# Group sort on one core: comparisons, masks, bases and products made one to three batches ahead

## The edit

In block0, the ring of hits grows from two buffers to four, and each comparison is issued three batches ahead of its product while counting and one batch ahead while ranking. A group's base (a scan and a subtraction) is made near the end of the group before it, at step 40 of 48, rather than at its step 0. VectorE's product of rank and hit moves from the fourth step of a batch to its second, the reduction from the fifth to the fourth, and TensorE's closing product from the fifth to the sixth. In sage1 the high one-hot and the mask are made one quad ahead, the first ones before the loop, and the four products of a quad are issued two before each of two tiles, where they were four before one. Buffers grow by one group or quad so that the last step ahead reads something.

```diff
+RING = 4
+PER_SLOT = BATCHES // RING
...
+                order.count_first(dve)
...
+                sort.spread_first(dve)
...
+        self.hits = sb("hits", [P, RING, BT, NT], BF16)
...
-    def hit(self, dve, tiles, k, used):
-
-        dve.wait_ge(self.hit_used[k], used)
-        keys = self.m.src_high[:, bass.ds(tiles, BT)].rearrange("p (t a) -> p t a", a=1).to_broadcast([P, BT, NT])
+    def hit(self, dve, group, i, used):
+
+        k = i % RING
+        if used is not None:
+            dve.wait_ge(self.hit_used[k], used)
+        keys = self.m.src_high[:, bass.ds(group * GT + i * BT, BT)].rearrange("p (t a) -> p t a", a=1).to_broadcast([P, BT, NT])
         blocks = self.m.iota[:, 0:NT].rearrange("p (a b) -> p a b", a=1).to_broadcast([P, BT, NT])
         self.nc.vector.tensor_tensor(self.hits[:, k], keys, blocks, ALU.is_equal).then_inc(self.hit_ready[k], 1)
 
+    def count_first(self, dve):
+        for i in range(RING - 1):
+            self.hit(dve, 0, i, None)
+
     def count(self, dve, g, i):
-        self.hit(dve, g * GT + i * BT, i % 2, g * (BATCHES // 2) + i // 2)
+        ahead, j = divmod(i + RING - 1, BATCHES)
+        self.hit(dve, g + ahead, j, (g + ahead) * PER_SLOT + j // RING)
...
-        pe.wait_ge(self.hit_ready[k], g * (BATCHES // 2) + i // 2 + 1)
+        pe.wait_ge(self.hit_ready[k], g * PER_SLOT + i // RING + 1)
...
+        self.hit(dve, 0, 0, G * PER_SLOT)
+        self.find_base(link, 0)
+
+    def find_base(self, link, n):
+        nc = self.nc
+        values = self.counts[:, bass.ds(n, 1)].rearrange("p a b j -> p (a b j)")
+        flat = lambda t: t.rearrange("p b j -> p (b j)")
+        link(nc.vector.tensor_tensor_scan(flat(self.upto[:]), self.m.ones[:, 0:1].to_broadcast([P, NT * BT]), values, 0.0, ALU.mult, ALU.add))
+        nc.vector.scalar_tensor_tensor(self.base[:].rearrange("p j b -> p b j"), self.upto[:], 1.0, values.rearrange("p (b j) -> p b j", b=NT),
+                                       ALU.add, ALU.subtract).then_inc(self.base_ready, 1)
...
-        k, half = i % 2, BATCHES // 2
+        k = i % RING
         link = LoopChain(dve, self.steps, n, 6)
         if role == 0:
-            self.hit(dve, n * GT + i * BT, k, n * half + i // 2 + G * half)
-        if s == 0:
-            values = self.counts[:, bass.ds(n, 1)].rearrange("p a b j -> p (a b j)")
-            flat = lambda t: t.rearrange("p b j -> p (b j)")
+            ahead, j = divmod(i + 1, BATCHES)
+            self.hit(dve, n + ahead, j, (n + ahead) * PER_SLOT + j // RING + G * PER_SLOT)
+        if s == 2:
             link.n = 0
-            link(nc.vector.tensor_tensor_scan(flat(self.upto[:]), m.ones[:, 0:1].to_broadcast([P, NT * BT]), values, 0.0, ALU.mult, ALU.add))
-            stt(self.base[:].rearrange("p j b -> p b j"), self.upto[:], 1.0, values.rearrange("p (b j) -> p b j", b=NT), ALU.add,
-                ALU.subtract).then_inc(self.base_ready, 1)
...
+        if s == 40:
             link.n = 5
-            link(tt(m.chunk_of[:, bass.ds(n * CHUNKS, CHUNKS)], self.moved[:], self.place[:], ALU.add))
-        if role == 3:
+            self.find_base(link, n + 1)
+        if role == 1:
             dve.wait_ge(self.ranked, n * BATCHES + i + 1)
             ranks = self.ps_rank[:, 0:BT * NT].rearrange("p (j b) -> p j b", b=NT)
             tt(self.picked[:], ranks, self.hits[:, k], ALU.mult).then_inc(self.picked_ready, 1)
-        if role == 4:
+        if role == 3:
             dve.wait_ge(self.picked_ready, n * BATCHES + i + 1)
             nc.vector.tensor_reduce(self.slot[:, bass.ds(n * GT + i * BT, BT)], self.picked[:], AX.X, ALU.add)
...
+            unused = 1 if k < RING - 1 else 0
+            pe.wait_ge(self.hit_ready[k], n * PER_SLOT + i // RING + 1 + G * PER_SLOT + unused)
             nc.tensor.matmul(out, self.before[:], hits, start=False, stop=True, skip_group_check=True).then_inc(self.ranked, 1)
-        if role == 4:
+        if role == 5:
             pe.wait_ge(self.picked_ready, n * BATCHES + i + 1)
             nc.tensor.matmul(out, self.rest[:], hits, start=False, stop=True, skip_group_check=True).then_inc(self.hit_used[k], 1)
...
-    def spread(self, dve, n, s):
-
-        nc, tt = self.nc, self.nc.vector.tensor_tensor
-        q, role = divmod(s, QU)
-        k, quads = q % 2, GT // QU
-        tiles = bass.ds(n * GT + q * QU, QU)
+    def spread_first(self, dve):
+        self.hots(0, 0)
+        dve.wait_ge(self.hots_ready, 1)
+        self.mask(0, 0)
+
+    def hots(self, n, q):
+        k, tiles = q % 2, bass.ds(n * GT + q * QU, QU)
         key = lambda t, width: t[:, tiles].rearrange("p (t a) -> p t a", a=1).to_broadcast([P, QU, width])
         places = lambda width: self.m.iota[:, 0:width].rearrange("p (a w) -> p a w", a=1).to_broadcast([P, QU, width])
+        self.nc.vector.tensor_tensor(self.high_hot[:, k], places(SPAN), key(self.high, SPAN), ALU.is_equal).then_inc(self.hots_ready, 1)
+
+    def mask(self, n, q):
+        k, tiles = q % 2, bass.ds(n * GT + q * QU, QU)
+        hot = self.high_hot[:, k].rearrange("p t (h a) -> p t h a", a=1).to_broadcast([P, QU, SPAN, REC])
+        rows = self.records[:, tiles].rearrange("p t (a k) -> p t a k", a=1).to_broadcast([P, QU, SPAN, REC])
+        self.nc.vector.tensor_tensor(self.masked[:, k], hot, rows, ALU.mult).then_inc(self.ready[k], 1)
+
+    def spread(self, dve, n, s):
+
+        q, role = divmod(s, QU)
+        quads = GT // QU
+        ahead, j = divmod(q + 1, quads)
         if role == 0:
-            dve.wait_ge(self.used[k], n * (quads // 2) + q // 2)
-            tt(self.high_hot[:, k], places(SPAN), key(self.high, SPAN), ALU.is_equal).then_inc(self.hots_ready, 1)
+            dve.wait_ge(self.used[(q + 1) % 2], n * (quads // 2) + (q + 1) // 2)
+            self.hots(n + ahead, j)
         if role == 1:
-            dve.wait_ge(self.hots_ready, n * quads + q + 1)
-            hot = self.high_hot[:, k].rearrange("p t (h a) -> p t h a", a=1).to_broadcast([P, QU, SPAN, REC])
-            rows = self.records[:, tiles].rearrange("p t (a k) -> p t a k", a=1).to_broadcast([P, QU, SPAN, REC])
-            tt(self.masked[:, k], hot, rows, ALU.mult).then_inc(self.ready[k], 1)
+            dve.wait_ge(self.hots_ready, n * quads + q + 2)
+            self.mask(n + ahead, j)
...
-        if role == 3:
-            if q == 0:
-                pe.wait_ge(self.kept, n)
-            pe.wait_ge(self.low_ready[k], n * (quads // 2) + q // 2 + 1)
-            pe.wait_ge(self.ready[k], n * (quads // 2) + q // 2 + 1)
-            for t in range(QU):
+        if role >= 2:
+            if role == 2:
+                if q == 0:
+                    pe.wait_ge(self.kept, n)
+                pe.wait_ge(self.low_ready[k], n * (quads // 2) + q // 2 + 1)
+                pe.wait_ge(self.ready[k], n * (quads // 2) + q // 2 + 1)
+            for t in (2 * role - 4, 2 * role - 3):
                 last = self.nc.tensor.matmul(self.ps[:, 0:SPAN * REC], self.low_hot[:, k, t], self.masked[:, k, t].rearrange("p h k -> p (h k)"),
                                              start=(q == 0 and t == 0), stop=(q == quads - 1 and t == QU - 1), skip_group_check=True)
-            last.then_inc(self.used[k], 1)
+            if role == 3:
+                last.then_inc(self.used[k], 1)
```

More of the change, by code:

```diff
@@ L573, in __init__ @@
         self.nc, self.m = nc, m
-        self.hits = sb("hits", [P, 2, BT, NT], BF16)
+        self.hits = sb("hits", [P, RING, BT, NT], BF16)
         self.ones, self.before, self.rest = (sb(n, [P, P], BF16) for n in ("ones_b", "before_b", "rest_b"))
-        self.counts = m.inv_degree[:, 0:G * NT * BT].rearrange("p (g b j) -> p g b j", g=G, b=NT)
+        self.counts = m.inv_degree[:, 0:(G + 1) * NT * BT].rearrange("p (g b j) -> p g b j", g=G + 1, b=NT)
         self.in_group, self.chunks, self.first = (sb(n, [P, G, NT]) for n in ("in_group", "chunks", "first"))
@@ L584, in __init__ @@
         self.ps_count, self.ps_rank = pb("ps_count", [P, 512]), pb("ps_rank", [P, 512])
-        self.hit_ready, self.hit_used = ([sem(f"{n}{k}") for k in range(2)] for n in ("hit_ready", "hit_used"))
+        self.hit_ready, self.hit_used = ([sem(f"{n}{k}") for k in range(RING)] for n in ("hit_ready", "hit_used"))
         self.constants, self.counted, self.counts_kept, self.base_ready, self.based, self.ranked, self.picked_ready, self.steps, self.placed = sem(
@@ L594, in prepare @@
         nc.vector.tensor_scalar(self.rest[:], m.before[:], -1.0, 1.0, ALU.mult, ALU.add).then_inc(self.constants, 1)
+        nc.vector.memset(self.counts[:, G], 0.0)
         for g in range(G):
@@ L598, in prepare @@
         link(nc.vector.tensor_scalar(self.place[:], m.iota[:, 0:CHUNKS], self.moved[:, 0:1], None, ALU.add))
-    def hit(self, dve, tiles, k, used):
-        dve.wait_ge(self.hit_used[k], used)
-        keys = self.m.src_high[:, bass.ds(tiles, BT)].rearrange("p (t a) -> p t a", a=1).to_broadcast([P, BT, NT])
+    def hit(self, dve, group, i, used):
```

(62 more changed lines are left out.)

## The program it belongs to

```python
# layer 0
msg = feat[src]
h_sum = jax.ops.segment_sum(msg, dst, num_segments=n)      # and the degree, the same with ones
# layer 1, its first aggregation (and again on x1)
agg = segment_sum(x[src], dst) / max(count, 1)
x1 = relu(agg @ Wl + x @ Wr + b)
# layer 2 sums by the other end of the edge
sums = jax.ops.segment_sum(msgs, row, num_segments=n_nodes)   # row is src
```

## Baseline

| what | measured |
|---|---|
| time, median of 3 runs | 9911.22 us (9910.22 to 9911.27) |
| profiled execution | 9897.54 us, its span 9895.7 us |
| busy over the span | PE 68%, DVE 52%, ACT 16%, POOL 64% |
| block0, counting, 48 to 384 us | PE 217.44, DVE 177.38, POOL 183.73 us busy; PE clock 0.53 |
| block0, ranking, 384 to 716 us | PE 178.56, DVE 212.97, POOL 203.71 us busy; PE clock 0.72 |
| block0, ranking, 716 to 1375 us | PE 389.25, DVE 416.31, POOL 417.16 us busy; PE clock 0.69 |
| sage1, 1449 to 2917 us | PE 917.16, DVE 694.12, ACT 412.97, POOL 866.55 us busy; PE clock 0.76 |
| sage2, 2995 to 4029 us | PE 809.23, DVE 535.70, POOL 781.24 us busy; PE clock 0.65 |
| gat, 4820 to 5859 us | PE 889.45, DVE 809.96, POOL 779.78 us busy; PE clock 1.00 |

### Profiler output for the unedited kernel

The page is one execution under the profiler, slowest core; times in us unless marked ns, Lnnn a source line. Parts: engine busy times, 40 slices in busy tenths (PEclk is TensorE's granted clock), DMA queues, the critical chain, the costliest instruction groups (busy, mean ns, idle before and its releaser), DMA issues. The chain is left out here.

```text
span 9895.7 us, 145564 instructions
## 1 busy us (share of the span) xinstructions
PE 6712.1 (68%) x32219; PEld 5224.0 (53%) x32219; DVE 5183.3 (52%) x17174; ACT 1567.6 (16%) x3639; POOL 6316.1 (64%) x6901
## 2 busy tenths in 40 slices
PE   5655556666666877896488886666666667876665
PEld 4444544444455666554477764444455556744443
DVE  5566664444445555368677754444522225744445
ACT  0000012222220000175000010000222225720000
POOL 5566645656567777730677746777477776737775
PEclk5577767777786666855799995555787778975555
DMA  2111121111113333300477762222577766532211
GB/s 74 37 43 43 45 58 38 38 37 38 37 53 109 105 105 105 106 23 8 129 222 221 222 185 64 53 53 53 114 191 192 191 192 138 148 126 53 53 53 53
DMA packets 651439, 941.57 MB, mean 95 GB/s; under 512 B 253820, under 2 KB 427892, under 8 KB 650812
## 3 DMA queue, kind: packets, MB, share of 16 engines
q0 software_dynamic: 252288, 606.77, 22.7%
q1 hardware_dynamic: 299360, 328.15, 10.6%
q10 hardware_dynamic: 99548, 4.42, 0.9%
HBM read 794.65 MB, written 144.18 MB: 95 GB/s over the span
## 5 line engine op out<-in xcount | busy, mean ns | idle before, releaser
L390 POOL DMA_INDIRECT sage_message<-t_x,all_src x832 | 877.3, 1054 | 662.4 <-PE sage_windows L542 368.8
L390 POOL DMA_INDIRECT block_message<-in_x,all_src x832 | 816.0, 981 | 536.4 <-PE block_windows L545 283.3
L390 POOL DMA_INDIRECT block_message<-t_rel,all_src x832 | 786.0, 945 | 428.3 <-issue 253.2
L2191 POOL DMA_INDIRECT eh_message<-t_q,all_position x896 | 846.3, 944 | 287.1 <-issue 271.4
L390 POOL DMA_INDIRECT rgcn_message<-t_rel,all_src x832 | 785.7, 944 | 358.9 <-issue 253.2
L542 PE MATMUL sage_window<-sage_hot,sage_message 128*128 128x128 f32 x3328 | 809.2, 398 | 249.3 <-DMA sage_message<-t_s,all_src 111.1
L542 PE MATMUL gat_window<-gat_hot,gat_message 128*128 128x128 f32 x6656 | 843.5, 280 | 175.5 <-DVE gat_hot L402 89.3
L390 POOL DMA_INDIRECT gat_message<-t_h,all_src x832 | 791.2, 951 | 261.9 <-issue 252.5
L390 POOL DMA_INDIRECT sage_message<-t_s,all_src x832 | 786.8, 946 | 259.4 <-issue 253.1
L816 PE MATMUL sage_ps_sort<-first_acc,sage_sort_low_hot 128*128 128x272 f32 x1664 | 640.6, 549 | 438.1 <-DVE first_acc L794 438.1
L542 PE MATMUL block_window<-block_hot,block_message 128*128 128x128 f32 x1664 | 639.1, 488 | 408.2 <-DMA block_message<-t_rel,all_src 329.4
(11 more groups left out here) (476 smaller groups left out, 13457.2 us busy)
## 6 DMA issues: line engine op xcount, KB each, us to landing
eh_window<-t_p SPq DMA_DIRECT2D x896, 64.0 KB
t_hidden<-eh_hidden SPq DMA_DIRECT2D x112, 512.0 KB, 3.0
sc_rows<-t_hidden SPq DMA_DIRECT2D x112, 512.0 KB, 3.5
eh_low_rows<-t_low SPq DMA_DIRECT2D x112, 256.0 KB
t_rel<-n_h SPq DMA_DIRECT2D x49, 512.0 KB, 2.6
eh_message<-t_q,all_position POOLq DMA_INDIRECT x896
block_message<-in_x,all_src POOLq DMA_INDIRECT x832, 2.5
sage_message<-t_x,all_src POOLq DMA_INDIRECT x832, 2.5
```

The lines of the kernel that those rows point to most:

```text
L390: pool.indirect_dma_start(message[u][:], None, table, bass.IndirectOffsetOnAxis(ap=index[:, it * U + u:it * U + u + 1], axis=0)).then_inc( ...
L2191: pool.indirect_dma_start(message[:, u, :], None, m.t_q, bass.IndirectOffsetOnAxis(ap=m.dst[:, it * U + u:it * U + u + 1], axis=0)).then_i ...
```

## Measured

The edit saved 5.6% of the run time.

The changed kernel takes 9355.49 us (median of 8 runs, 9349.83 to 9358.58), the kernel before 9911.25 us beside it (8 runs, 9879.54 to 9925.92). The ratio is 0.944, with a 95% interval of 0.943 to 0.9451: 556 us less. The profiled execution's span is 9351.3 us, against 9895.7 us before.

A forecast was written before the change was run, and what follows sets the result against it. Gathers were to set the pace once TensorE's waits went: a 652.1 us ceiling from GpSimd's waits, less about 170 us (some 40 for masks, the rest unevenness), leaves 480 us, so 9430 us, 8 chances in 10 for 9320 to 9580.

The forecast's parts named there:

- What bounds the stretch: Sage1 and block0: TensorE waits for VectorE's products, GpSimd waits for TensorE to free a half; afterwards the gathers set the pace.
- All five waits of TensorE: Mask 438.1 us in sage1; block0 hits 83.9 counting, 113.4 ranking, product 102.1, base 61.4: nearly all 798.9 us to go.
- The sum: Gain left after about 170 us is taken off the ceiling: 480 us, 270 in sage1 and 210 in block0.
- The ceiling: Most the change could gain: GpSimd's waits for TensorE, 368.8 us in sage1 plus 283.3 us in block0, 652.1 us.
- 40 us taken off for masks: Sage1: with GpSimd standing less, more gathers are issued under a mask and take longer, some 40 us.
- 130 us taken off for unevenness: Rest of about 170 us: group ends, the pass finding starts, halves where TensorE at lower clock outlasts eight gathers.
- The way to a slower kernel: Masks stretch all sage1 gathers, some 210 us more; block0's early product makes VectorE wait for TensorE: 10120 us, slower 0.04.

## Review

### Why the prediction was right, and where a step missed

The main cause is that GpSimd, which gathers the messages, no longer waits for TensorE to free their buffers. It waited 368.8 us in sage1 (the aggregation in which records are moved) and 283.3 us in block0 (the one in which hits are counted and edges ranked) before, and 7.1 and 8.0 us after, because TensorE no longer stands for masks, hits and products that VectorE made in the moment they were due. With sage1's mask made for the quad just due, and all else as in the changed kernel, the kernel took 9785.64 us against 9355.49 us, TensorE's wait for the mask went from 13.8 to 518.3 us and GpSimd's for TensorE from 7.1 to 460.4 us. With block0's hits made for the batch just due it took 9516.4 us.

- **What bounds the stretch.** I had read two engines that hold each other up, with the wait reaching the gathers. That held. The Trainium skill, in Perfetto Trace Analysis, section Optimization Strategy, advises to find the gaps between slices on the engine in question and to see what they wait for; here the trace agrees: before, TensorE had the highest occupancy in sage1 (917.16 of 1468 us), and its largest sum of gaps there, 438.1 us for the mask, was the one that paid.
- **All five waits of TensorE named as reaching the end.** This step missed for one of them, and in part for another. I named 61.4 us of waits for the ranking's base; with the base put back alone TensorE waited 60.0 us for it and the ranking grew by only 3.7 us, as the gathers took as long anyway (GpSimd waited 8.7 us for TensorE in the ranking, against 3.7 us in the changed kernel). With the product of rank and hit put back too, the ranking grew by 50.8 us, 47.1 us of it the product's. With the hits of the ranking made in time TensorE waited 140.1 us for them and the ranking grew by 42.1 us. The sum did not suffer, because it was taken from GpSimd's waits and not from TensorE's.
- **The ceiling, 652.1 us of GpSimd's waits for TensorE.** Too high by 57 us: a wait for TensorE had the 0.30 us in it that GpSimd spends between any two gathers. With 188 fewer such waits, these gaps grew from 217.9 to 248.7 us in sage1 and from 224.5 to 250.8 us in block0.
- **40 us taken off for masks that lengthen more gathers.** Right in kind, 53.0 us in size: the gathers of sage1 were busy 877.3 us before and 930.3 us after. Without any masks they were busy 792.9 us, and sage1 took 1034.9 us where it takes 1173.5 us.
- **130 us taken off for unevenness**, above all for halves in which TensorE would still be longer than eight gathers. This was the term most wrong: GpSimd waits 15.1 us in all, and the ends of both stretches grew shorter besides: from the last gather's issue to the last addition it was 15.6 us in block0 and 18.0 us in sage1, and is now 5.7 and 5.0 us, 22.9 us less together.
- **The sum.** 652.1 - 15.1 of waits still there - 57.1 of gaps - 55.9 of longer gathers (53.0 in sage1, 2.9 in block0) + 22.9 at the ends = 547 us, against 544.4 us by the span and the 480 us that I forecast. The two large errors, 57 us of gaps not seen and 115 us of unevenness that did not come, went opposite ways, and that they partly cancelled is luck. 9355.49 us lies in the range given, 9320 to 9580, by the mechanism that was forecast.
- **The way to a slower kernel, 10120 us.** Masks were to stretch every gather of sage1 to 1.72 us, and block0's early product was to make VectorE wait for TensorE. Of the 827 gathers issued from 1180 us on, 306 overlap a mask in time and take 1395 ns on average, the other 521 take 955 ns; the mean over all 832 is 1118 ns. VectorE did not stand at all before the early product (0.0 us over 104 of them).

By parts, 556 us come from sage1's mask ahead (282.8 us with a quad's four products still issued at once; the pairs show no gain beyond the 8.5 us between those two runs, which is less than the 17 us that sage1 varies by with its code unchanged, and without the mask ahead they cost 127.3 us), from the hits ahead while counting (105 us), and from the ranking (152 us). In ranking the parts overlap: hits ahead are worth 42.1 us where base and product are early and 101.2 us where they are late (937.5 - 836.3).

The granted clock rose with the change, from 0.76 to 0.87 in sage1 and from 0.52 to 0.77 while counting, and it followed the waits: with the hits made in time, counting was back at 0.53, and with the mask in time sage1 was back at 0.75. What the clock gave of the gain no run separates. An estimate from rows of the kernel before, TensorE's busy time and its waits for VectorE's additions at the old clock: sage1 would need 917.16 + 121.6 = 1039 us, less than the 1173.5 us it takes, so the early mask suffices there; counting would need 233.73 + 35.9 = 270 us, more than the 254.3 us it takes, so some 15 of its 105 us came with the clock. In ranking a higher clock alone does not give the new pace: before, slices of 65 us of the ranking at 0.79 to 0.81 held 43 to 47 gathers, 1.38 to 1.51 us each, where the ranking now has 811 / 623 = 1.30 us a gather at 0.80.

### What to carry to other kernels

Price a just-in-time product by the wait of the engine that will set the pace once it is gone (here GpSimd with its gathers), not by that of the engine that stands in front of the product (here TensorE): 94.4 us of TensorE's waits for hits cost 108.7 us while counting, and 60.0 us of its waits for the base cost 3.7 us in the ranking. The ceiling is the pace-setter's idle time less the gap that each of its instructions needs anyway. Reordering the consumer without making the product earlier can turn against you: issuing the sort's products in pairs cost 127.3 us until the mask was made ahead.

### What the runs showed of the hardware

A gather's descriptors take GpSimd longer when a mask (VectorE, two SBUF operands, 128x1088, 1.29 us) runs at the same time. The timeline of the changed kernel in sage1, with start, length, engine and line:

```profile
1709.52 0.94 POOL L392 DMA_INDIRECT sage_message<-t_x,all_src  x1 [0.30 <-issue]
...
1710.52 1.29 DVE L815 TENSOR_TENSOR first_acc<-sage_sort_high_hot,first_acc 128x1088 f32<-128x1088 f32 x1
1710.77 1.86 POOL L392 DMA_INDIRECT sage_message<-t_x,all_src  x1 [0.30 <-issue]
...
1712.93 0.94 POOL L392 DMA_INDIRECT sage_message<-t_x,all_src  x1 [0.30 <-issue]
```

The gather issued under the mask takes 1.86 us, its neighbours 0.94 us, and the mask keeps its 1.29 us. Over 832 gathers this is 137.4 us, and sage1 took 138.6 us more than in the kernel that leaves the masks out. How many gathers are stretched varies from kernel to kernel, and the stretch goes with it: with the ranking's base put back alone 144 gathers under a mask took over 1.2 us and sage1 1156.7 us, in the changed kernel 160 and 1173.5 us, with a quad's four products at once 171 and 1182.0 us. The Trainium skill's GPSIMD Engine Reference, section Specifications, says that GpSimd shares its SBUF interfaces with VectorE and contends with instructions of two SBUF inputs; the trace agrees, 1118 ns on average with masks and 953 ns without.

The granted clock does not follow the busy share in these two aggregations. The stretches of the changed kernel, with span, busy times and counts by engine and the PE clock:

```profile
51.00:306.00 255.00, 185.00 (x931) 155.47 (x930) 187.44 (x544) 0.00 (x0) 191.81 (x195) 0.77 0.21 58
306.00:1117.00 811.00, 521.62 (x2735) 441.98 (x2734) 606.92 (x1756) 0.00 (x0) 613.61 (x623) 0.80 0.20 51
```

```profile
1194.00:2368.00 1174.00, 808.83 (x3324) 612.28 (x3324) 712.20 (x2092) 411.73 (x1030) 917.32 (x820) 0.87 0.18 46
2455.00:3485.00 1030.00, 810.96 (x3325) 656.17 (x3323) 529.66 (x1665) 0.00 (x0) 779.02 (x825) 0.65 0.36 105
```

Sage1 keeps TensorE busy 808.83 of 1174 us at 0.87, sage2 (an aggregation with nothing beside it) 810.96 of 1030 us at 0.65; what makes the difference stays open.
